# Threshold search on turned probabilities in the second routing, and the turned context ahead of the head masks in cross attention

**Profile.** One profiled execution on the slowest core, in us unless ns is written; L12 is line 12 of the kernel. 1 busy time (PEld: TensorE's weight loads), 2 busy tenths in 40 slices (PEclk: granted clock), 3 DMA queues, 4 the chain that ended last, 5 costly groups with the idle time before them and its releaser, 6 DMA issues. The chain is left out here.

```text
span 2463.0 us, 61114 instructions
## 1 busy us (share of the span) xinstructions
PE 1970.0 (80%) x21420; PEld 1596.1 (65%) x21421; DVE 1512.1 (61%) x2852; ACT 1316.7 (53%) x2225; POOL 1264.4 (51%) x1236
## 2 busy tenths in 40 slices
PE   5877776899855799999999999947959899701696
PEld 3555544667632579999999998936846676501585
DVE  5999984777739543434434434356847777576665
ACT  4666645788733544444444444425647878520354
POOL 4777754666610345545545545432236666450585
PEclk8999977999968899999999999968979999855798
DMA  2111101010044423223223233230010000170221
GB/s 75 40 39 38 38 22 48 28 34 26 22 146 162 144 42 51 48 48 52 46 49 52 46 50 50 44 79 29 34 56 27 27 26 30 45 245 4 58 79 37
DMA packets 111920, 136.30 MB, mean 55 GB/s; under 512 B 11644, under 2 KB 100351, under 8 KB 111808
## 3 DMA queue, kind: packets, MB, share of 16 engines
q0 software_dynamic: 31680, 48.25, 10.7%
q1 hardware_dynamic: 71328, 77.33, 9.6%
q10 hardware_dynamic: 8800, 9.18, 1.1%
HBM read 77.56 MB, written 42.21 MB: 49 GB/s over the span
## 5 line engine op out<-in xcount | busy, mean ns | idle before, releaser
L1818 POOL DMA_INDIRECT x_kept<-L_y,L_token x142 | 252.9, 1781 | 366.5 <-DVE L_gate L1940 209.2
L255 PE MATMUL L_HB<-L_xT_hi,L_up_hi 128*128 128x256 f16 x1320 | 362.5, 275 | 6.2 <-DVE L_xT_lo L1928 6.0
L255 PE MATMUL L_YB<-L_down_hi,L_hT_hi 128*128 x1320 | 359.9, 273 | 6.3 <-DVE L_r L1959 5.1
L256 PE MATMUL L_HB<-L_xT_lo,L_up_hi 128*128 128x256 f16 x1320 | 362.4, 275 | 0.0
L257 PE MATMUL L_HB<-L_xT_hi,L_up_lo 128*128 128x256 f16 x1320 | 362.2, 274 | 0.0
L257 PE MATMUL L_YB<-L_down_hi,L_hT_lo 128*128 x1320 | 359.8, 273 | 0.0
L256 PE MATMUL L_YB<-L_down_lo,L_hT_hi 128*128 x1320 | 359.8, 273 | 0.0
L1934 DVE TENSOR_TENSOR L_hT_lo<-L_h,L_hT_hi 128x512 f16<-128x512 f32 x330 | 226.4, 691 | 205.4 <-ACT L_hT_hi L1895 205.4
L1788 POOL DMA_INDIRECT L_rows<-gated_rows,L_token x188 | 189.5, 1008 | 251.5 <-POOLq L100 111.2
L1885 ACT ACTIVATE L_xT_hi<-L_XB 128x512 f16<-128x512 f32 x94 | 55.8, 594 | 414.0 <-PE L_XB L1837 413.9
L1894 ACT ACTIVATE L_h<-L_HB 128x512 f32<-128x512 f32 x330 | 197.0, 597 | 117.0 <-PE L_HB L257 102.9
(11 more groups left out here) (467 smaller groups left out, 6078.5 us busy)
## 6 DMA issues: line engine op xcount, KB each, us to landing
gated_rows<-L_x ACTq DMA_DIRECT2D x2, 4224.0 KB, 18.4
x_kept<-L_x SPq DMA_DIRECT2D x2, 4096.0 KB
r_raw<-in_L_ffn_W SPq DMA_DIRECT2D x16, 512.0 KB
r_raw<-in_L_ffn_up_w SPq DMA_DIRECT2D x10, 512.0 KB
r_raw<-in_L_ffn_down_w SPq DMA_DIRECT2D x10, 512.0 KB
ga_xt<-in_xT SPq DMA_DIRECT2D x16, 256.0 KB, 2.8
ga_xb<-in_x SPq DMA_DIRECT2D x16, 256.0 KB, 2.7
L_x<-ga_xn SPq DMA_DIRECT2D x16, 256.0 KB, 2.5
```

The lines of the kernel that those rows point to most:

```text
L255: pe.matmul(out, s_hi, m_hi, start=start, stop=False)
L256: pe.matmul(out, s_hi, m_lo, start=False, stop=False)
L1818: pool.indirect_dma_start(x_rows, token(s, t), y[s % RING][:, t, :], None, compute_op=ALU.add).then_inc(added, 16)
```

**Timings so far.**

| | us |
|---|---|
| median of 3 runs | 2465.62 (2463.61 to 2470.04) |
| profiled execution | 2464.77, span 2463.0 |
| busy PE / DVE / ACT / POOL | 1970.0 / 1512.1 / 1316.7 / 1264.4 |
| sum of a round's flags (L1658), 15 times | 0.953 mean |
| thr taken over (L1664), 45 instructions | 16.4 |
| low weight halves on POOL (L1461), 8 + 8 | 19.8 + 17.0 |
| granted clock of PE, 2180 to 2260 | 0.50 of full |
| first routing, 720 to 730, 730 to 740: PE busy, granted clock | 9.23 of 10, 0.72; 9.29 of 10, 1.00 |
| PE waits for L1x_neg_max (L1123 for L1018), 1900 to 2100 | 12.2, 14 times |
| PE waits for L0x_neg_max, 500 to 600 | 6.2, 6 times |
| one pair of the second cross attention, 1900 to 1919: PE, DVE, ACT, POOL busy | 16.88, 13.80, 14.93, 13.06 |

**Task.**

```python
# both cross attentions: 16 heads of 16
scores = einsum('bhqd,bhkd->bhqk', Q, K) / sqrt(16); attn = softmax(scores)
ctx = einsum('bhqk,bhkd->bhqd', attn, V); return ctx @ Wo + bo

# second layer of experts: T = 4096 tokens, E = 8 experts, cap = T // E = 512
probs = softmax(xt @ Wg);  pT = probs.T
_, top_idx = top_k(pT, cap)                       # each expert takes its 512 best tokens
sel = zeros((E, T), bool).at[arange(E)[:, None], top_idx].set(True)
masked = where(sel, pT, -inf);  assigned = sel.any(axis=0)
tok2exp = where(assigned, argmax(masked, axis=0), argmax(pT, axis=0))
weights = take_along_axis(probs, tok2exp[:, None], axis=1)[:, 0]
for e in range(E):                                # W1[e] 256x512, W2[e] 512x256
    out += where(tok2exp == e, weights, 0)[:, None] * (gelu(xt @ W1[e]) @ W2[e])
```

**Change tried.** In cross attention ScalarE writes the high part of the turned context before the first two masked head copies instead of after them. In the second routing TensorE turns the probabilities once, so that a partition holds 256 tokens of one expert (16 partitions for each expert), in PSUM. A round is then three comparisons with one candidate for each partition, whose outputs are summed by the same instruction, one matmul with a matrix that marks the partitions of the same expert, and a count of how many candidates were reached. After the search the threshold goes back to all partitions in two 16-bit halves. The low halves of the weights are made by TensorE and ScalarE as in the first routing, one block of weights on TensorE behind each round's matmul; the loops of the search are written out.

```diff
@@ cross_attention, ScalarE step @@
                 exp(p, 1)
-                if more:
-                    split_q(p + 1, 1 - u, (0, 1))
                 if before:
                     ctxT_hi(p - 1)
+                if more:
+                    split_q(p + 1, 1 - u, (0, 1))
                 exp(p, 2)
@@ router @@
-        on_tensor = decide is top_experts
-        if on_tensor:
-            minus = sb("minus_ident", [P, P], F16)
-            REST = [ps(f"REST{a}", [P, CUT // 2]) for a in range(4)]
+        minus = sb("minus_ident", [P, P], F16)
+        REST = [ps(f"REST{a}", [P, CUT // 2]) for a in range(4)]
...
-        def cut_lo(eng, n):
-            cut, source, e, blocks, size = jobs[n]
-            eng.wait_ge(cut_high, n + 1)
-            eng.tensor_tensor(cut.lo[:, e, blocks, :], blocks_of_raw(n), cut.hi[:, e, blocks, :],
-                              ALU.subtract).then_inc(cut_low, 1)
...
-                after(sp, rest_done if on_tensor else cut_low, n + 1 - RAWS)
+                after(sp, rest_done, n + 1 - RAWS)
...
-        @block.gpsimd
-        def _(pool):
-            if not on_tensor:
-                for n in range(len(jobs)):
-                    cut_lo(pool, n)
...
@@ selected_expert, tensor @@
-        with pe.Fori(0, BITS // 2) as i:
+        pe.wait_ge(rows_ready, 1)
+        for s in range(2):
+            last = pe.transpose(VALUES[:, s, :], by_row[:, s, :, :].rearrange("p e b -> p (e b)"), mem.ident)
+        last.then_inc(values_ready, 1)
+        for i in range(BITS // 2):
             pe.wait_ge(part_done, i + 1)
-            pe.matmul(TOT[:].rearrange("p c e -> p (c e)"), mem.ones, part[:].rearrange("p c e -> p (c e)"),
-                      start=True, stop=True).then_inc(tot_done, 1)
+            pe.matmul(TOT[:, 0, 0:3], same_expert[:].rearrange("p e b -> p (e b)"), counts[:], start=True, stop=True).then_inc(tot_done, 1)
+            piece(i)
+        pe.wait_ge(spread_ready, 1)
+        pe.matmul(TOT[:].rearrange("p c e -> p (c e)"), mem.ones, spread[:].rearrange("p c e -> p (c e)"),
+                  start=True, stop=True).then_inc(spread_done, 1)
+        for n in range(BITS // 2, 2 * E):
+            piece(n)
@@ selected_expert, vector @@
-        values = by_expert.unsqueeze(1).to_broadcast([P, 3, E, NB])
-        with dve.Fori(0, BITS // 2) as i:
-            dve.tensor_tensor(cand[:], thr[:].unsqueeze(1).to_broadcast([P, 3, E]), bits[:], ALU.bitwise_or)\
-                .then_inc(cand_done, 1)
-            dve.wait_ge(cand_done, i + 1)
-            dve.tensor_tensor(flags[:], values, cand[:].bitcast(F32).unsqueeze(3).to_broadcast([P, 3, E, NB]),
-                              ALU.is_ge).then_inc(flags_done, 1)
-            dve.wait_ge(flags_done, i + 1)
-            dve.tensor_reduce(part[:], flags[:], AX.X, ALU.add).then_inc(part_done, 1)
+        dve.tensor_copy(same_expert[:], mem.of_expert.unsqueeze(2).to_broadcast([P, E, ER]))
+        for s in range(2):
+            last = dve.tensor_copy(by_row[:, s, :, :],
+                                   soft.p[:, ER * s:ER * (s + 1), :].rearrange("p b e -> p e b"))
+        last.then_inc(rows_ready, 1)
+        link(dve.memset(thr[:], 0))
+        dve.wait_ge(values_ready, 1)
+        for i in range(BITS // 2):
+            shift = BITS - 2 - 2 * i
+            for c in range(3):
+                last = dve.tensor_scalar(cand[:, c:c + 1], thr[:], (c + 1) << shift, None, ALU.bitwise_or)
+            link(last)
+            for c in range(3):
+                last = dve.tensor_scalar(flags[:, c, :], VALUES.rearrange("p s t -> p (s t)"), cand[:, c:c + 1].bitcast(F32), 0.0,
+                                         ALU.is_ge, ALU.add, accum_out=counts[:, c:c + 1])
+            last.then_inc(part_done, 1)
             dve.wait_ge(tot_done, i + 1)
-            dve.tensor_scalar(enough[:], TOT[:], float(CAP), None, ALU.is_ge).then_inc(enough_done, 1)
-            dve.wait_ge(enough_done, i + 1)
-            dve.tensor_scalar(bits[:], bits[:], 2, None, ALU.logical_shift_right)
-            for c in range(3):
-                dve.copy_predicated(thr[:], enough[:, c, :], cand[:, c, :])
-                dve.drain()
+            dve.tensor_scalar(enough[:], TOT[:, 0, 0:3], float(CAP), None, ALU.is_ge)
+            link(dve.drain())
+            link(dve.tensor_reduce(reached[:], enough[:], AX.X, ALU.add))
+            link(dve.tensor_scalar(cand[:, 0:1], reached[:], float(1 << shift), None, ALU.mult))
+            link(dve.tensor_tensor(thr[:], cand[:, 0:1], thr[:], ALU.bitwise_or))
+        dve.tensor_scalar(thr_16[:, 0:1], thr[:], 16, None, ALU.logical_shift_right)
+        link(dve.tensor_scalar(thr_16[:, 1:2], thr[:], 0xffff, None, ALU.bitwise_and))
+        link(dve.tensor_copy(halves[:], thr_16[:]))
+        dve.tensor_tensor(spread[:], expert_row.unsqueeze(1).to_broadcast([P, 2, E]),
+                          halves[:].unsqueeze(2).to_broadcast([P, 2, E]), ALU.mult).then_inc(spread_ready, 1)
+        dve.wait_ge(spread_done, 1)
+        link(dve.tensor_copy(both[:], TOT[:]))
+        link(dve.tensor_scalar(both[:, 0, :], both[:, 0, :], 16, None, ALU.logical_shift_left))
+        link(dve.tensor_tensor(thr_all[:], both[:, 0, :], both[:, 1, :], ALU.bitwise_or))
```

More of the change, by code:

```diff
@@ L984, in step @@
                 exp(p, 1)
+                if before:
+                    ctxT_hi(p - 1)
                 if more:
                     split_q(p + 1, 1 - u, (0, 1))
-                if before:
-                    ctxT_hi(p - 1)
                 exp(p, 2)
@@ L1423, in router @@
         raw_loaded = [sem(f"raw_loaded{a}") for a in range(RAWS)]
-        cut_high, cut_low = sem("cut_high"), sem("cut_low")
+        cut_high = sem("cut_high")
         minus_ready, rest_done, rest_read = sem("minus_ready"), sem("rest_done"), sem("rest_read")
-        on_tensor = decide is top_experts
-        if on_tensor:
-            minus = sb("minus_ident", [P, P], F16)
-            REST = [ps(f"REST{a}", [P, CUT // 2]) for a in range(4)]
+        minus = sb("minus_ident", [P, P], F16)
+        REST = [ps(f"REST{a}", [P, CUT // 2]) for a in range(4)]
         rest = decide(mem, sem, sb, ps, logits, routed, gates_ready)
@@ L1466, in _ @@
             for n, (cut, source, e, blocks, size) in enumerate(jobs):
-                after(sp, rest_done if on_tensor else cut_low, n + 1 - RAWS)
+                after(sp, rest_done, n + 1 - RAWS)
                 sp.dma_start(blocks_of_raw(n), source[:, blocks, e, :]).then_inc(raw_loaded[n % RAWS], 16)
-        @block.gpsimd
-        def _(pool):
-            if not on_tensor:
-                for n in range(len(jobs)):
-                    cut_lo(pool, n)
         @block.tensor
         def _(pe):
-            if on_tensor:
-                pe.wait_ge(minus_ready, 1)
+            pe.wait_ge(minus_ready, 1)
             rest["tensor"](pe, lambda n: rest_of(pe, n))
@@ L1484, in _ @@
             rest["scalar"](act)
-            if on_tensor:
-                act.activation(minus[:], mem.ident16[:], ACT.Copy, scale=-1.0).then_inc(minus_ready, 1)
+            act.activation(minus[:], mem.ident16[:], ACT.Copy, scale=-1.0).then_inc(minus_ready, 1)
             for n, (cut, source, e, blocks, size) in enumerate(jobs):
@@ L1489, in _ @@
                 act.activation(cut.hi[:, e, blocks, :], blocks_of_raw(n), ACT.Copy).then_inc(cut_high, 1)
-                if on_tensor and n:
+                if n:
                     rest_to_low(act, n - 1)
@@ L1494, in _ @@
                     act.dma_start(x_gates, mem.x[:]).then_inc(gates_stored, 16)
-            if on_tensor:
-                rest_to_low(act, len(jobs) - 1)
+            rest_to_low(act, len(jobs) - 1)
             act.wait_ge(gates_stored, 16)
@@ L1600 @@
 BITS = 30
+ER = P // E
 def selected_expert(mem, sem, sb, ps, logits, routed, gates_ready):
     soft = Softmax(sem, sb, logits)
-    thr = sb("thr", [P, E], U32)
-    bits, cand, enough = (sb(n, [P, 3, E], U32) for n in ("bits", "cand", "enough"))
-    flags, part = sb("flags", [P, 3, E, NB]), sb("part", [P, 3, E])
+    thr, cand, reached = sb("thr", [P, 1], U32), sb("cand", [P, 3], U32), sb("reached", [P, 1])
+    by_row, flags, counts = sb("by_row", [P, 2, E, ER]), sb("flags", [P, 3, 2 * P], F16), sb("counts", [P, 3])
+    enough, totals, thr_16 = sb("enough", [P, 3]), sb("totals", [P, 3]), sb("thr_16", [P, 2], U32)
+    halves, spread = sb("halves", [P, 2]), sb("spread", [P, 2, E])
+    both, thr_all = sb("both", [P, 2, E], U32), sb("thr_all", [P, E], U32)
+    part, same_expert = sb("part", [P, E]), sb("same_expert", [P, E, ER])
+    expert_row = mem.ident.rearrange("p (e b) -> p e b", b=ER)[:, :, 0]
     above, equal, first = (sb(n, [P, NB, E]) for n in ("above", "equal", "first"))
@@ L1617, in selected_expert @@
     numbers, table = SlotNumbers(sb, routed), TokenTable(sem, sb, ps, routed)
-    TOT = ps("TOT", [P, 3, E])
+    TOT = ps("TOT", [P, 2, E])
     BEFORE = ps("BEFORE", [P, NB, E])
```

(49 more changed lines are left out.)

**After the run.** Run time went down by 2.9%.

The kernel after takes 2395.93 us, the median of 4 runs (2394.01 to 2397.64). The kernel before takes 2467.54 us, also the median of 4 runs (2463.61 to 2470.04). The ratio is 0.9711, with a 95% interval from 0.9693 to 0.9729: 71.6 us less.

The account below looks back on a forecast made before the run. The second routing was taken as bound by VectorE's 15 rounds with TensorE's sum between them, 94.6 us. Gains of 32 us there and 18 us in cross attention gave 2465.6 - 32 - 18 = 2415 us, range 2398 to 2440.

Parts of the forecast that it names:

- GpSimd's 22 us: Second routing, first 45 us: VectorE's instructions stretch while GpSimd makes low halves; taking GpSimd out should remove 22 us.
- A round of 3.5 us: Second routing's search: estimated length of one new round, where an undisturbed old one lasts 4.81 us.
- The comparisons: Search round: three comparisons of 256 elements, about 1.4 us together, replace 1.53 us of comparison and 0.95 us of summing.
- A block of weights on TensorE: Each search round: four float32 and two float16 passes, about 2.6 us at full clock, up to twice that lower.
- The lower clock at the start: Second routing: TensorE's clock rises under the weight work as in the first routing, about 5 us lost first.
- the rival, in which it stays low: TensorE stays at lower clock: rounds 6 us, loop 90 us, cross attention gives nothing, 2467 us; no separate chance given.
- Turning the probabilities and spreading the threshold: Second routing, outside the search loop: added work put at 6 us beside a loop of 57 us.
- the predicted 32 us: Second routing's gain: 63 instead of 95 us, from a 57 us loop plus 6 us of turning and spreading.
- 0.6 us on each of 32 pairs: Cross attention, both layers: the swap brings VectorE's maximum forward about 1 us; 0.6 us gained per pair, 18 us.
- All four terms: Round 3.5 us, clock loss about 5 us, turning and spreading 6 us, cross attention 0.6 us a pair.

**Why the prediction had the direction right and the gain too small.**

**The main cause.** The change made the kernel faster by 71.6 us (2467.54 to 2395.93 us, ratio 0.9711); 2415 us was predicted, 2398 to 2440. Most of it is the second routing, with its leaner search and the low halves of the weights made by TensorE instead of GpSimd: with that part alone the kernel took 2425.73 us, 42 us less than the kernel before, and the stage from the finished probabilities to the use of the threshold fell from 95.4 to 50.2 us in the whole change. The swap in cross attention alone, ScalarE's high part of the turned context ahead of the masked head copies, gave 2438.51 us, 27 us less than the kernel before beside it (2465.31 us). They lie in different stages and add up.

**What the routing's 45 us are made of.** The stage, with the swap in cross attention in every kernel, was measured so:

| second routing, us | low halves by GpSimd | by TensorE |
|---|---|---|
| old search, loop | 95.2 | not tried |
| old search, written out | 87.2 | 65.0 |
| new search | 61.1 | 50.2 |

Without GpSimd the old search gains 22.1 us, and the new one only 10.9 us. The new search is worth 26.1 us beside GpSimd and 14.8 us without it. So in this stage the two halves of the change overlap in 11 us: one takes GpSimd away, and the other leaves fewer short instructions that GpSimd can hold up. GpSimd stretched instructions by 19.2 us in the written-out old search and by 10.1 us in the new one, which is 9 of the 11 us. The overlap rests on these stages, one trace each, and not on the whole times: GpSimd's leaving gave 20 us with the old search (2435.10 to 2415.17 us) and 11 us with the new one (2406.81 to 2395.93 us), but 17 and 14 us by the ratios to the kernel before, each to some 6 us. Neither "GpSimd leaves" nor "the search is leaner" is the whole cause; both gave large parts.

**GpSimd's 22 us: right for the old search.** The prediction took the stretched instructions of the first 45 us at 22 us and had them vanish. In the kernel before they were stretched by 22.6 us: 1.9 us on the comparison, and 20.7 us on the short instructions that shift the bits, form the candidates and take the threshold over. None of this is left. The written-out old search with the low halves by TensorE was 22.1 us shorter in this stage, which is 19.2 us of stretched instructions and 3.0 us less waiting for TensorE's sum at its higher clock, so that this near equality is partly luck. What GpSimd held up was seen with the new search beside it: an instruction on one element for each partition, with two inputs in SBUF, took 836 ns in the mean instead of 160 ns, and ended with GpSimd's 2.12 us instruction to within 0.02 us, while 45 comparisons that read PSUM kept their 481 ns. The Trainium skill, "SBUF — State Buffer", section "SBUF: two separate sides", calls the ports that VectorE and GpSimd share an exclusive lock, which VectorE needs in two-port modes or with two inputs in SBUF beside a GpSimd instruction that reads SBUF, while its own pair of ports never waits. The trace agrees, in the ends that coincide (to 0.02 us) and in the comparison that was spared (481 ns).

**A round of 3.5 us: too long, the step that failed most.** The comparisons were put at 1.4 us and took 1.29 us; the sum on TensorE and its wait, with the short instructions that form the next candidates, were sized at the 2.1 us left over and took 1.65 us (2.94 less 1.29). The whole round was 2.94 us, VectorE's chain with the sum in it; 15 times 0.56 us is 8 us. The 3.5 us was an estimate without terms for the 2.1 us, and that part was mis-sized by 0.45 us. A block of weights on TensorE, put at 2.6 us (the medians of its six matmuls add up to 3.1 us, but they overlap), took 2.39 us. It fitted, and TensorE still waited 0.30 us for VectorE in nearly every round.

**The lower clock at the start: 5 us expected, 2 us measured.** The granted clock was 0.50 (1.2 GHz) from 2145 to 2150 us, with TensorE busy 4.92 of 5.00 us, then 0.85 and 1.00 (2.4 GHz). One round took 4.71 us, the first 3.14 us, all later ones 2.94 to 3.15 us. That the clock would rise under this work was right; the rival, in which it stays low and each round waits for a block of 5 us, describes that one round.

**Turning the probabilities and spreading the threshold: 6 us expected, about 3 us measured.** From the copy of the gates to the first comparison it was 2.03 us, against 0.77 us before; from the end of the last round to the threshold's use 2.18 us (2189.73 to 2191.91), against 0.23 us. Together that is 3.2 us more. With the 8 us of the rounds and the 3 us of the clock, these 3 us make, to within 1 us, the 13 us by which the routing's 45 us exceed the predicted 32 us.

**Cross attention: mechanism right, size too small.** The prediction had VectorE stand for the turned context, its next maximum come late and TensorE stand for that, and put 0.6 us on each of 32 pairs. The two waits fell as it said, VectorE's from 2.06 to 0.84 us and TensorE's from 1.0 to 1.1 us to 0.13 us in that place. A pair became 0.83 us shorter (17.96 to 17.13 us, the mean of 17.06 and 17.21 us), and 32 times 0.83 is 26.6 us: most of the 0.9 to 1.0 us came through, where the prediction let 0.6 us of it through. That the wait on VectorE is what mattered was shown by moving VectorE's low part behind the maximum, with ScalarE's old order: 2445.99 us, 19 us faster, three quarters of the swap's gain. The rest, some 7 us, shows as TensorE's waits for the maximum: over eight pairs they were 8.3 us before, 1.1 us with the swap and 3.4 us with this order, 0.3 us a pair between the two. In this order the second maximum comes 0.6 us later; that this is what delays the later ones is read from the timelines and was not tried.

**The range.** All four terms were sized to the cautious side, and their errors (8, 3, 3 and 8 us) added up in one direction; the range of 2398 to 2440 us allowed for a gain of 26 to 68 us on the 2465.6 us it started from, and not for 71.6.

**What to carry to other kernels.**

Where VectorE and GpSimd work side by side, look at each short VectorE instruction on SBUF, first those with two inputs: it can cost nearly a whole instruction of GpSimd (up to 1.99 us here for one element). One with a single input on 128x24 elements suffered too (751 ns for 178 ns in the mean), while comparisons that read PSUM did not. Moving the partner's work to an idle TensorE removed the waits here; moving the input of a short instruction to PSUM was not tried. Two halves of a change that remove the same wait do not add in full: cross them, as in the table above, before crediting either. On an engine that works in order, a wait for another engine is charged to whatever comes behind it, so what is ready early should go ahead of what nobody waits for yet, on both sides of the handover.

**What the runs showed of the hardware beyond what was expected.**

- A VectorE comparison of 128x256 float32 from PSUM, with one candidate for each partition and a summed output, takes 481 ns and is followed by a read of the accumulator of 84 ns; back to back such pairs start 0.40 us apart, less than the duration of one.
- In the old search a reduction of 128x768 from SBUF never stretched beside GpSimd (952 to 954 ns in 15), while the comparison before it, with two inputs in SBUF, went from 1.53 to 3.42 us once.
- Writing the search's loop out removed most of the idle time ahead of a round's first instruction: a round beside an idle GpSimd took 4.48 us (2213.90 to 2218.38) instead of 4.81 us.
